# TensorE's order at the end of a head group: gate units, transposes, scores and sums of squares at other places

**Trace summary.** How to read it: one execution, slowest core, us unless ns; L and a number is a source line. 1 busy time by engine, 2 the same in 40 slices (tenths; PEclk the granted TensorE clock), 3 DMA queues, 4 the chain that set the end, 5 groups by cost and what they waited for, 6 DMA issues and landing times.

```text
span 663.9 us, 10987 instructions
## 1 busy us (share of the span) xinstructions
PE 609.0 (92%) x3485; PEld 430.1 (65%) x3485; DVE 453.4 (68%) x766; ACT 394.9 (59%) x532; POOL 432.0 (65%) x373
## 2 busy tenths in 40 slices
PE   3987999999998999999998999999999999989986
PEld 1655567855786567855676557865677567757655
DVE  6796985299724985289734985289735985287845
ACT  4876655666565655666566655766566654752422
POOL 4264899459971799548981799548982899514401
PEclk9998999999998999999999999999999999999979
DMA  8320201020000201020010201020010102900001
GB/s 276 98 64 2 76 3 43 0 75 5 8 37 3 77 3 42 1 74 5 1 43 3 77 3 42 0 75 4 2 43 2 34 3 50 207 5 1 1 0 64
DMA packets 13704, 25.81 MB, mean 39 GB/s; under 512 B 6276, under 2 KB 9732, under 8 KB 13264
## 3 DMA queue, kind: packets, MB, share of 16 engines
q1 hardware_dynamic: 13360, 23.77, 12.8%
q10 hardware_dynamic: 288, 1.31, 0.5%
HBM read 22.21 MB, written 2.03 MB: 37 GB/s over the span
## 4 chain that ended last, share of the span: by engine, by line
POOL 30%; issue 29%; PE 26%; DVE 10%; ACT 2%; DMA 1%; POOLq 1%; SPq 0%; DVEq 0%; ACTq 0%
PE proj L480 10%; POOL y_all L1497 9%; POOL conv L1471 8%; PE misc L571 7%; POOL sq_half L1505 5%; POOL w_lo L1485 4%; DVE conv L1059 2%; PE proj L605 2%; POOL rstd L1513 1%; DMA conv<-xT 1%; POOL sq_sum L1508 1%; POOL wo_nw L1460 1%; PE misc L552 1%; DVE mix_all L1161 1%; DVE mix_all L1088 1%
## 5 line engine op out<-in xcount | busy, mean ns | idle before, releaser
L1471 POOL TENSOR_TENSOR conv<-conv,shifted 128x506 f32<-128x506 f32 x96 | 160.3, 1672 | 121.2 <-DVE conv L1059 120.9
L1088 DVE TENSOR_TENSOR mix_all<-mix_all,score 128x768 f32<-128x768 f32 x112 | 122.5, 1094 | 55.3 <-ACT mix_all L915 55.0
L480 PE MATMUL proj<-x_hi,w_hi 128*128 128x512 f32 x264 | 117.1, 443 | 14.6 <-DVE conv L1059 12.5
L915 ACT ACTIVATE mix_all<-lmat 128x768 f32<-128x768 f32 x112 | 90.3, 807 | 45.3 <-PE lmat L523 45.2
L1059 DVE SCALAR_TENSOR_TENSOR conv<-proj,taps,conv 128x510 f32<-128x510 f32 (+1 forms) x152 | 112.7, 742 | 2.7
L571 PE MATMUL misc<-wo_nw,y_all 128*128 128x256 f32 x448 | 104.4, 383 | 3.9 <-DVE score L1079 3.9
L480 PE MATMUL proj<-x_hi,w_lo 128*128 128x512 f32 x264 | 104.8, 397 | 0.0
L480 PE MATMUL proj<-x_lo,w_hi 128*128 128x512 f32 x264 | 104.1, 394 | 0.0
L871 ACT ACTIVATE conv<-proj,taps 128x512 f32<-128x512 f32 x76 | 58.9, 775 | 69.7 <-PE proj L480 69.5
L571 PEld LDWEIGHTS misc<-wo_nw,y_all 128*128 128x128 f32 x448 | 83.4, 190 | 20.8 <-DVE score L1079 7.1
L1497 POOL TENSOR_TENSOR y_all<-y_all,gate 128x256 f32<-128x256 f32 x112 | 96.0, 864 | 0.0
(11 more groups left out here) (217 smaller groups left out, 991.1 us busy)
## 6 DMA issues: line engine op xcount, KB each, us to landing
w_raw<-w_in SPq DMA_DIRECT2D x14, 640.0 KB, 4.4
wo_raw<-w_out SPq DMA_DIRECT2D x8, 512.0 KB, 4.4
conv<-w_v SPq DMA_DIRECT2D x4, 512.0 KB, 8.4
w_raw<-w_o SPq DMA_DIRECT2D x4, 512.0 KB, 15.9
w_raw<-w_in ACTq DMA_DIRECT2D x2, 640.0 KB, 7.1
conv<-xT SPq DMA_DIRECT2D x2, 512.0 KB, 7.4
acc<-x_rows SPq DMA_DIRECT2D x1, 1024.0 KB, 7.2
cs_l<-cs_l_dram SPq DMA_DIRECT2D x64, 9.0 KB
```

Of the source, the lines that this page charges most:

```text
L480: mm = pe.matmul(unit_bank(n, u), lhsT=w[:, j, k, :], rhs=x[:, k, half * HALF:(half + 1) * HALF], start=(i == 0), stop=(i == len(parts) - 1))
L915: act.activation(mix_all[:, q % MIXES, :], pair, ACT.Exp, scale=-1.0).then_inc(exp_done, 1)
L1088: dve.tensor_tensor(mix[q % MIXES][:, :, :, :], mix[q % MIXES][:, :, :, :], score[b % 2][:, :].rearrange("p (c l) -> p c l", c=3).unsqueez ...
L1471: pool.tensor_tensor(dst, dst, src, ALU.add).then_inc(conv_done, 1)
```

**Timings so far.**

| | before |
|---|---|
| time, median of 3 | 665.04 us (664.23 to 665.38) |
| the profiled execution: time, span | 665.68 us, 663.9 us |
| TensorE (PE) busy | 609.0 us, 92% |
| VectorE (DVE) busy | 453.4 us, 68% |
| ScalarE (ACT) busy | 394.9 us, 59% |
| GpSimd (POOL) busy | 432.0 us, 65% |
| granted TensorE clock, mean | 0.987 |

**Task.**

```python
proj = einsum('bld,pd->blp', x, W_in)            # gate, x, B, C of a group: 4 + 4 + 1 + 1 tiles of 128 channels
hbc  = silu(conv1d(hbc) + conv_b)                # 4 taps along the tokens
scores = einsum('bclhn,bcshn->bhcls', C_c, B_c)
Y_diag = einsum('bhcls,bcshp->bclhp', scores * Lmat, xdt)   # Lmat = exp of differences of the decays' sums
...
g   = (Y + D * x) * silu(gate)
var = mean(g * g over the group's 512 channels)  # "sums of squares"
out += (g * rsqrt(var + EPS) * norm_weight) @ W_out.T
```

**Modification.** The sum of squares of batch 0 moves one step forward, ahead of the scores of batch 3; as `MISC` is made from the table, the order in which the two `misc` banks are used changes with it, and so does VectorE's order of taking. At the group's end the first gate unit goes ahead of the sum of squares of batch 2, the others move so that no gate unit is left for the next group's opening, where the last one stood between the transposes and the scores.

```diff
 BESIDE = [
     [("x0", 1), ("u", 0)], [("x1", 1), ("u", 1)], [("s", 1)], [("u", 2)],
     [("x0", 2), ("u", 3)], [("x1", 2), ("u", 4)], [("s", 2)], [("u", 5)],
-    [("x0", 3), ("u", 6)], [("x1", 3), ("u", 7)], [("s", 3)], [("u", 8), ("q", 0)],
+    [("x0", 3), ("u", 6)], [("x1", 3), ("u", 7)], [("q", 0), ("s", 3)], [("u", 8)],
     [("oa", 0), ("ob", 0)], [("u", 9), ("q", 1)], [("oa", 1), ("ob", 1)], [],
 ]
...
                 turn(g, k, 0, 0)
                 turn(g, k, 0, 1)
-                if not (isinstance(g, int) and g == 0):
-                    unit(g, UNITS - 1)
                 scores(g, k, 0)
                 differences(g, 0)
...
                 mixed(g, QS - 1)
                 units(2 * SPLIT_T + 1, 1)
+                units(CONV_U, 1)
                 sum_squares(g, BATCH - 2)
                 project_out(g, BATCH - 2, 0)
                 project_out(g, BATCH - 2, 1)
-                units(CONV_U, 3)
+                units(CONV_U + 1, 2)
                 sum_squares(g, BATCH - 1)
-                units(CONV_U + 3, 1)
+                units(CONV_U + 3, 2)
                 project_out(g, BATCH - 1, 0)
-                units(CONV_U + 4, 1)
+                units(CONV_U + 5, 1)
                 project_out(g, BATCH - 1, 1)
-                units(CONV_U + 5, 2)
+                units(CONV_U + 6, 2)
                 open_group(g + 1, 1 - k)
```

**After the run.** New time over old: 1.0312, so slower.

The changed kernel takes 684.29 us (median of 4 runs, 681.11 to 689.61), the kernel before 664.63 us (median of 4 as well): ratio 1.0312, 95% interval 1.0230 to 1.0394. It is slower by 19.7 us, where the forecast's sum was 10.6 us (675 us) and 679 us the upper end of its range.

A forecast was written before the change was run, and what follows sets the result against it. TensorE, busy 92% of the span, was taken to bound the kernel; 1.5 - 0.39 + 0.5 - 0.1 = 1.5 us in each of 7 groups, together 10.6 us more, gave 675 us, 80% range 669.5 to 679.

The forecast's parts named there:

- The direction: Whole kernel: slower by over 0.2%, chance 0.88; within 0.2%, 0.04; faster by over 0.2%, 0.08.
- the later projection: First output projection, behind batch 3's scores that need x1's bank: starts 1.5 us later per group, 0.55 us saving already counted.
- 0.39 us for the sum of squares: Sum of squares of batch 2: a gate unit ahead covers its 0.39 us wait for GpSimd's tile sum in each group.
- 0.5 us for the opening: Group's end: scores directly behind the transposes need x0's bank, a new wait of 0.4 to 0.6 us.
- an earlier exponential: Group's end: the exponential starts a little earlier, giving 0.1 us back per group.
- The two savings: Per group: the projection's 0.55 us wait for masked scores and the 0.39 us wait for the tile sum both go.
- The way to a faster kernel that was named: Batch 3's scores find their bank free in most groups: 3 us less, 662 us; faster by over 0.2%, chance 0.08.

**Why the prediction was wrong.**

**The direction and the main place were right.** The prediction said that a sum of squares moved ahead of the scores of batch 3 shifts these scores to the other PSUM bank, so that they wait for VectorE's taking of x1 of the same batch. In the trace of the changed kernel they do: 1.90 to 1.92 us in each of 7 groups, 13.3 us together. With that line of the table alone the kernel took 680.4 us, 14.2 us more than the kernel before beside it. This is the main cause, about 14 of the 19.7 us.

**The step that failed is the sum: it had no term for the clock.** It was 1.5 us for the later projection, less 0.39 us for the sum of squares, plus 0.5 us for the opening, less 0.1 us for an earlier exponential: 1.5 us per group, 10.6 us in all. Every term in it is idle time of TensorE, and as idle time it was right. The waits at the touched places are 10.0 us longer in the changed kernel, and TensorE's whole idle time 11.3 us. In the two groups in which the clock stayed whole, the output projection came 1.5 us later, as forecast. What the sum took for granted is that the matmuls behind a wait keep their length. They did not. The granted clock went from full to half behind the 1.9 us standstill in 5 of 7 groups, and matmuls of 0.39 us took 0.63 us; there the projection came 3.1 us later in three groups and 4.5 us in two. The time lost to the clock was 18.5 us a run, against 10.5 us in the kernel before (mean of 7 runs, taken beside the experiments). These 8 us and the 10 us of waits make 18 of the 19.7. Another 1.2 us is TensorE standing still 0.6 us longer at each of the loop's two turns, and what remains is within the interval. With the 11.3 us of idle time alone the kernel would have taken about 676 us, inside the forecast range.

**That the standstill pulls the clock down was shown by filling it.** With eight matmuls, whose result nobody reads, in the gap, the scores were held up as before, but the clock fell at none of the 7 places. The kernel took 677.8 us, 1.018 times the kernel before instead of 1.031 times, with more work to do. With a real projection unit in the gap, taken from behind the scores, it took 672.5 us, and again the clock fell at none of the 7 places. A part of the moved sum's cost stayed even so: 0.25 to 0.9 us a group from the scores of batch 2 to the first output projection, some 5 us in all. Where it is 0.9 us, some 0.4 us lie ahead of the scores (0.23 us of it as a wait), 0.26 us at the moved sum, which has 0.62 us from its start to the next matmul's where it had 0.36, and 0.2 us behind the scores. That the order of the banks costs nothing of its own is therefore not shown.

**The wait at the opening was sized right, its company not.** The prediction gave 0.4 to 0.6 us for the scores directly behind the transposes, and they wait 0.46 us. The changed group's end alone cost 5.6 us, though, not the 0.5 us which seven such waits less the 2.7 us saved come to. With the last gate unit put back between transposes and scores, and all else of the new end kept, the kernel took 0.9951 times the kernel before: the wait was gone, and the saving stayed. So that unit's place is what made the new end slow. The wait does not account for all of it. TensorE also stood still longer at the loop's two turns in all four traces that have the wait (5.4 to 5.9 us together, against 4.3 to 4.7 us in the three without), a cost that the prediction did not have. And the kernel with the new end alone lost 3.7 us more to the clock than the kernel before. That the wait causes this loss is not shown: two other kernels with the same wait, those with work in the gap at the scores of batch 3, lost only 0.7 us more and 0.4 us less.

**The two savings were real, but one needed no gate unit.** The projection's wait of 0.56 us for the masked scores went, and so did the 0.38 us at the sum of squares of batch 2. With the table's line alone the latter went too, since TensorE came to it later than GpSimd's sum. In the kernel with both edits it can be saved only once, so that the gate unit put ahead of it bought nothing there.

**The way to a faster kernel that was named did not occur.** It had VectorE less far behind in most groups than in the one read. The seven waits differ by 0.02 us in the changed kernel and by 0.04 us with the table's line alone. In every group TensorE waits for VectorE's convolution some 5 us ahead (0.8 us in all seven before), which probably keeps the two in step. So one group spoke for all.

The Trainium skill, "TensorE: Matmul & The Clock Gate", section "What's actually happening", says that TensorE's clock passes a gate with two states, half rate for an idle engine and full rate for a busy one, 1.2 and 2.4 GHz. The traces here agree: the clock reads 1.00 or 0.50 and in between only in stretches that hold a change. The same section says that the hardware watches in a rhythm of its own that is not set by the kernel; that would fit equal waits of 1.9 us of which 5 bring the clock down and 2 do not, and runs of one kernel from 681.1 to 689.6 us, but no run here tests it.

**What to carry to other kernels.**

Where buffers rotate by an order made from a table, moving one use gives every use behind it another buffer: look up whose release each of them now waits for, and when in the trace that release comes. When a change makes the bounding TensorE stand still, add to the wait what the clock may cost behind it, here another 8 us on top of 10 us, and read it from the lengths of equal matmuls at full and at half clock. If a wait can't be avoided, put a unit of other work into it rather than behind it; here that took the kernel from 684.3 to 672.5 us and brought the loss to the clock back to what it was before. Then compare a stretch with the same work in both traces: an equal time of two whole kernels can hide a cost that another one makes up for. And don't stop at a change that lost: the half of this one that moves the gate units earlier, without the last of them, made the kernel 0.5% faster.

**What was not expected of the hardware.**

- A standstill of 1.9 us within an otherwise dense stream was followed by half clock in 5 of 7 equal cases, each of them costing 1.7 or 3.4 us of full-speed time, about as much as the wait itself or nearly twice as much. With the moved sum of squares alone it was 4 of 7, and in the kernels with work in the gap none of 14.
- Less than 2 us of array work whose result nobody reads, put into the same gap, kept the clock whole in 7 of 7 cases.
- A wait of 0.46 us at the opening inside the loop's body was followed by no fall of the clock (clock 1.00). With the same wait ahead of the loop's turn, TensorE stood still 2.6 to 3.0 us at the turn, against 1.9 to 2.4 us in the traces without it; why it did is open.
